# First attention: where the reciprocals, the zz products, v and the even maxima stand

## The edit

The Newton step writes the reciprocals back into their own bank of PSUM (4 or 5) in place of the SBUF tile `yneg`, and `zz` reads them there; the products with v that reuse these banks wait for `zz` instead of the Newton step. `zz` of the second half moves from the third column run of the next unit to the end of its second, straight behind the Newton step; `zz` of the first half moves to between the two maxima of the fifth run. Both projections of v stand in the fourth run. In each run TensorE does the even maximum run of the next unit ahead of the two score slots instead of between them. The first two maximum runs change places, as do the last two score slots, VectorE takes maximum 5 ahead of 4, and the q and k projections go ahead of the turn of the maxima. A wait of the router's constants, for 6 maxima in place of 5, is left out below.

```diff
...
         y0 = [rall, sb("y0b", [P, BLK])]
-        yneg = sb("yneg", [P, BLK])
         zr = [sb("zr0", [P, BLK]), sb("zr1", [P, BLK])]
...
                  (1, ((0, 0, 0, 512),)), (1, ((1, 0, 0, 512),)), (1, ((2, 0, 0, 512),)), (1, ((3, 0, 0, 512),)),
-                 (1, ((4, 0, 0, 512),)), (1, ((5, 0, 128, 384), (7, 384, 384, 128))), (1, ((6, 0, 256, 256),)))
+                 (1, ((4, 0, 0, 512),)), (1, ((6, 0, 256, 256),)), (1, ((5, 0, 128, 384), (7, 384, 384, 128))))
         NS = len(SLOTS)
         WIDTH = tuple(sum(piece[3] for piece in pieces) for _, pieces in SLOTS)
-        ADDED = (1, 3, 4, 5, 6, 7, 8, 9, 11, 12)
-        MASKED = {0: 1, 1: 3, 2: 4, 7: 5, 8: 7, 9: 8}
+        ADDED = (1, 3, 4, 5, 6, 7, 8, 9, 10, 12)
+        MASKED = {0: 1, 1: 3, 2: 4, 7: 5, 8: 6, 9: 8}
         NM = 8
...
 
-        MAX_RUNS = [((0, 0, 0), (2, 0, P)), ((1, 0, 0),), ((3, 0, 0),), ((4, 0, 0),), ((5, 0, 0),), ((6, 0, 0),), ((7, 0, 0),),
+        MAX_RUNS = [((1, 0, 0),), ((0, 0, 0), (2, 0, P)), ((3, 0, 0),), ((4, 0, 0),), ((5, 0, 0),), ((6, 0, 0),), ((7, 0, 0),),
                     ((4, 1, 0), (6, 1, P)), ((5, 1, 0),), ((7, 1, 0),)]
...
             elif r == 6:
-                pe.wait_ge(s_v, 2 * n + 1)
+                pe.wait_ge(s_mx, NR * n + 6)
                 if n == 1:
...
                     pe.wait_ge(s_v, 1)
+            elif k == 0:
+                pe.wait_ge(s_mx, NR * n + 7)
             else:
-                pe.wait_ge(s_mx, NR * n + (5, 7)[k])
+                pe.wait_ge(s_v, 2 * n + 1)
             for t in range(4):
...
             elif j > 1:
-                pe.wait_ge(s_mx, NR * (u + 1) + j)
+                pe.wait_ge(s_mx, NR * (u + 1) + (5 if j == 6 else j))
             bank = 2 * (j % 2)
...
                 else:
-                    pe.wait_ge(s_nw, 2 * u - 1)
+                    pe.wait_ge(s_zz, 2 * u - 1)
             elif j == 3 and not first:
-                pe.wait_ge(s_nw, 2 * u)
+                pe.wait_ge(s_zz, 2 * u)
             for t, at, o, wd in pieces:
...
                     mm = pe.matmul(banks[HP[h], 4 + half, o:BLK], v[:, w, t, HP[h]], pr[:, g % NRING, h, at:at + wd],
-                                   start=(t == 0), stop=(t == 4 * half + 2))
+                                   start=(t == 0), stop=(t == (2, 7)[half]))
             mm.then_inc(s_pv, 1)
...
             for i in range(NS // 2):
-                scores_pe(pe, u, w, 2 * i, first, last)
                 if not last:
                     max_pe(pe, n, x_, 2 * i)
+                scores_pe(pe, u, w, 2 * i, first, last)
                 scores_pe(pe, u, w, 2 * i + 1, first, last)
...
                     pv_pe(pe, u, w, 3, first)
+                elif i == 3:
+                    sums_pe(pe, u, 0)
                     if not last:
                         v_pe(pe, n, x_, bn, 0, 6)
-                elif i == 3:
                     if not first:
                         out_pe(pe, u - 1)
-                    sums_pe(pe, u, 0)
                     pv_pe(pe, u, w, 4, first)
-                    pv_pe(pe, u, w, 5, first)
                     if not last:
                         v_pe(pe, n, x_, bn, 1, 6)
+                    pv_pe(pe, u, w, 5, first)
                 else:
-                    if not last:
-                        turn_pe(pe, n, 0, 2)
                     if n < 2 * PAIRS - 1:
...
                         qk_pe(pe, n + 1, w, (n + 1) // PAIRS, 1)
+                    if not last:
+                        turn_pe(pe, n, 0, 2)
                     pv_pe(pe, u, w, 6, first)
...
                     z_act(act, u, 0)
-                    if not last:
-                        v_act(act, n, x_, 0, 6)
                 elif i == 3:
...
                     if not last:
+                        v_act(act, n, x_, 0, 6)
                         v_act(act, n, x_, 1, 6)
                 else:
-                    if not last:
-                        mrow_act(act, n, x_, 0, 2)
                     if n < 2 * PAIRS - 1:
...
                         hi_act(act, n + 1, w, 1)
+                    if not last:
+                        mrow_act(act, n, x_, 0, 2)
 
...
             dve.wait_ge(s_nt, k + 1)
-            dve.scalar_tensor_tensor(out=yneg[:, :], in0=banks[:, 4 + sbk, :], scalar=2.0, in1=y0[sbk][:, :],
+            dve.scalar_tensor_tensor(out=banks[:, 4 + sbk, :], in0=banks[:, 4 + sbk, :], scalar=2.0, in1=y0[sbk][:, :],
                                      op0=ALU.subtract, op1=ALU.mult).then_inc(s_nw, 1)
...
                     ins = dve.tensor_tensor(zz[odd * DH:(odd + 1) * DH, h, sbk * half:(sbk + 1) * half],
-                                            zr[sbk][HP[h], odd:BLK:2], yneg[HP[h], odd:BLK:2], ALU.mult)
+                                            zr[sbk][HP[h], odd:BLK:2], banks[HP[h], 4 + sbk, odd:BLK:2], ALU.mult)
             ins.then_inc(s_zz, 1)
...
                 if not last:
-                    max_dve(dve, n, 2 * i)
-                if i == 2 and not first:
-                    z_dve(dve, u - 1, 1)
+                    max_dve(dve, n, 2 * i if i != 2 else 5)
+                if i == 4:
+                    z_dve(dve, u, 0)
                 if not last:
-                    max_dve(dve, n, 2 * i + 1)
+                    max_dve(dve, n, 2 * i + 1 if i != 2 else 4)
                 if i == 0 and not last:
...
                         newton_dve(dve, u - 1, 1)
+                        z_dve(dve, u - 1, 1)
                 elif i == 2 and first:
...
                 elif i == 3:
+                    newton_dve(dve, u, 0)
                     if not first:
                         xacc_dve(dve, u - 1)
-                    newton_dve(dve, u, 0)
                 elif i == 4:
...
                         lo_dve(dve, n + 1, w, 1)
-                    z_dve(dve, u, 0)
 
...
```

More of the change, by code:

```diff
@@ L797, in router_const_pe @@
                 pe.wait_ge(s_fca, 1)
-                pe.wait_ge(s_mx, NR + 5)
+                pe.wait_ge(s_mx, NR + 6)
                 pe.matmul(banks[:, 7, BLK // 2:BLK // 2 + NE0], wpT[:, :], simk[:, :], start=True, stop=True).then_inc(s_fcp, 1)
```

## The computation

```python
q = jnp.einsum('bse,hde->bhsd', x, Wq) + bq[None, :, None, :]
k = jnp.einsum('bse,hde->bhsd', x, Wk) + bk[None, :, None, :]
v = jnp.einsum('bse,hde->bhsd', x, Wv) + bv[None, :, None, :]
scores = jnp.einsum('bhsd,bhtd->bhst', q, k) / scale
scores = jnp.where(causal[None, None], -jnp.inf, scores)
att = jax.nn.softmax(scores, axis=-1) / scale
z = jnp.einsum('bhst,bhtd->bhsd', att, v)
z = z.reshape(b, s, h * dh)          # without moving the heads behind the sequence
return z @ proj
```

## The kernel as it stood

| what | value |
|---|---|
| time, median of 3 (range) | 1251.79 us (1251.09 to 1256.2) |
| the profiled execution: time, span | 1252.09 us, 1250.3 us |
| busy over the span: PE, DVE, ACT, POOL | 1057.7, 789.5, 706.4, 565.5 us |
| from 60 to 680 us (the units): PE, DVE, ACT, POOL busy | 506.52, 415.94, 285.64, 369.66 us |
| the same stretch: mean granted clock of TensorE | 0.89 |
| chain that ended last, by engine | PE 51%, DVE 30%, issue 10% |
| chain, by line: zz L697 | 10%, the largest |
| one unit (402 to 441 us): PE, DVE busy | 31.97, 27.57 us |
| the same unit: zz on the chain | 409.01 to 411.72 us and 424.06 to 430.31 us, each time with maxima behind it |
| the same unit: 512-column matmuls of L443 | 0.39 to 0.50 us for two around 422 us, 0.43 us of chain for each pair around 433 us |

### Its profile

The page is one execution under the profiler, slowest core; times in us unless marked ns, Lnnn a source line. Parts: engine busy times, 40 slices in busy tenths (PEclk is TensorE's granted clock), DMA queues, the critical chain, the costliest instruction groups (busy, mean ns, idle before and its releaser), DMA issues.

```text
span 1250.3 us, 18772 instructions
## 1 busy us (share of the span) xinstructions
PE 1057.7 (85%) x6927; PEld 635.1 (51%) x6927; DVE 789.5 (63%) x1454; ACT 706.4 (56%) x1031; POOL 565.5 (45%) x482
## 2 busy tenths in 40 slices
PE   4878779787978788877976669999999939999998
PEld 3545445554655545544553632223322228878876
DVE  6766675767676776667655542223422158999998
ACT  3444444444544454444542248999999937665664
POOL 2355555556565665555665000000000015878876
PEclk9788898888888998889988669999999968999999
DMA  2000000000000000002000000000000000311210
GB/s 82 7 7 8 1 7 7 7 1 7 7 8 7 2 8 7 7 1 50 1 1 1 1 2 7 12 12 12 11 12 9 9 5 2 119 69 67 84 50 34
DMA packets 24928, 23.52 MB, mean 19 GB/s; under 512 B 17613, under 2 KB 20317, under 8 KB 23821
## 3 DMA queue, kind: packets, MB, share of 16 engines
q1 hardware_dynamic: 24844, 22.42, 6.3%
HBM read 19.20 MB, written 1.11 MB: 16 GB/s over the span
## 4 chain that ended last, share of the span: by engine, by line
PE 51%; DVE 30%; issue 10%; ACT 5%; SPq 1%; POOL 1%; DMA 1%; DVEq 0%; ACTq 0%; POOLq 0%
DVE zz L697 10%; PE banks L1054 9%; PE banks L469 7%; PE banks L1042 6%; DVE big L1359 5%; PE banks L443 3%; PE banks L396 3%; PE banks L339 3%; PE banks L488 3%; PE banks L477 2%; PE banks L449 2%; DVE banks L676 2%; PE banks L445 2%; PE banks L447 2%; DVE mxa L671 2%
## 5 line engine op out<-in xcount | busy, mean ns | idle before, releaser
L773 POOL TENSOR_TENSOR pacc<-pacc,prob 128x1024 f32<-128x1024 f32 (+3 forms) x160 | 280.3, 1752 | 123.7 <-ACT prob L569 114.0
L569 ACT ACTIVATE prob<-banks 128x1024 f32<-128x1024 f32 (+1 forms) x160 | 148.4, 939 | 216.0 <-PE banks L449 203.9
L1063 ACT ACTIVATE prob<-banks 128x1024 f32<-128x1024 f32 x256 | 238.7, 1099 | 21.4 <-PE banks L1042 21.4
L1392 POOL TENSOR_TENSOR big<-prob,big 128x512 fp32r<-128x512 f32 x108 | 165.0, 1547 | 59.7 <-ACT big L1342 33.2
L469 PE MATMUL banks<-prob,v 128*64 128x512 f32 (+3 forms) x768 | 146.9, 513 | 2.1 <-POOL prob L762 2.1
L443 PE MATMUL banks<-big 64*128 64x512 f32 (+3 forms) x384 | 81.2, 418 | 69.6 <-DVE mxa L671 69.6
L697 DVE TENSOR_TENSOR zz<-zr,yneg 64x256 f32<-64x256 f32 x128 | 138.5, 1082 | 1.4
L1054 PE MATMUL banks<-prob,v 128*32 128x512 f32 x1024 | 137.1, 608 | 0.8 <-DVE pacc L1071 0.3
L1348 ACT ACTIVATE prob<-banks,w 128x512 f32<-128x512 f32 x144 | 94.4, 685 | 71.5 <-PE banks L1310 71.3
L1008 POOL TENSOR_TENSOR wqkv<-wqkv 64x512 f32<-64x512 f32 x8 | 8.3, 1032 | 261.7 <-DVE wqkv L1004 261.7
L762 POOL TENSOR_SCALAR_AFFINE_SELECT prob<-prob 128x256 f32<-128x256 f32 x128 | 51.1, 411 | 147.1 <-ACT prob L569 147.1
(11 more groups left out here) (221 smaller groups left out, 1757.9 us busy)
## 6 DMA issues: line engine op xcount, KB each, us to landing
prob<-gate_rows SPq DMA_DIRECT2D x8, 1024.0 KB, 4.5
w<-in_experts SPq DMA_DIRECT2D x9, 514.0 KB, 3.6
wqkv<-in_wqkv SPq DMA_DIRECT2D x16, 193.0 KB, 2.4
x<-in_x SPq DMA_DIRECT2D x4, 256.0 KB, 4.1
zz<-pacc SPq DMA_DIRECT2D x64, 16.0 KB
wpr<-pacc SPq DMA_DIRECT2D x64, 16.0 KB
out<-x SPq DMA_DIRECT2D x4, 256.0 KB, 2.3
wpr<-in_wpr SPq DMA_DIRECT2D x1, 512.0 KB, 5.9
```

The costliest lines, as they stand in the source:

```text
L569: act.activation(pr[:, g % NRING, :, 0:wd], banks[:, 2 * (j % 2):2 * (j % 2) + 2, 0:wd], ACT.Exp, scale=SCALE0).then_inc(s_exp, 1)
L773: pool.tensor_tensor(pacc[:, half, :, o:BLK], pacc[:, half, :, o:BLK], p_[:, :, at:at + wd], ALU.add).then_inc(s_padd, 1)
L1063: act.activation(prob[:, n % NP1, :], banks[:, 2 * (n % 3):2 * (n % 3) + 2, :].rearrange("p b c -> p (b c)"), ACT.Exp, scale=2 * SCALE1).t ...
L1392: pool.tensor_tensor(act2[1][:, tb % 2, i, :], hid[:, tb % 2, i, :], act2[0][:, tb % 2, i, :], ALU.subtract).then_inc(s_hlP, 1)
```

## Timing with the edit

The kernel now needs 9.6% less time.

The changed kernel took 1134.15 us (median of 4, 1133.46 to 1134.97), the kernel before 1253.99 us beside it: a ratio of 0.904, 95% interval 0.901 to 0.907, so 119.8 us less. The forecast was 1167 us, with a range of 1140 to 1198 us.

What follows compares the result with a forecast made beforehand. TensorE was taken to set the pace in the first attention's units, with VectorE ending most of its idleness; 75 + 20 - 10 = 85 us gained gave 1167 us, 8 times in 10 between 1140 and 1198.

Steps and rivals of the forecast that it cites:

- 75 from waits removed: First attention's units: of 90.7 us that scores and q and k projections wait for maxima, 75 us counted as removed.
- 20 from the clock: First attention's units: shorter stalls keep the clock, 0.89 on average, nearer to full; 20 us of TensorE's 506 counted.
- 10 given back to new waits: First attention's units: slot products waiting on zz, and maxima now standing ahead of scores, put at 10 us.
- TensorE's waits for VectorE set the pace of the units: First attention's 16 units: TensorE busy 506.5 of 620 us, idle 113; VectorE, late through zz, ends most of that idleness.
- zz would take 0.40 to 0.45 us: zz with reciprocals in PSUM: 0.4 to 0.45 us whatever GpSimd does, from 1.08; about 83 us less VectorE work.
- the reciprocals cost the same to write in PSUM: VectorE's Newton step: it costs the same in PSUM.
- The strongest way to a slower time: zz keeps 1.08 us because zr stays in SBUF; 15 units each lose about 0.7 us net, ending at 1262 us.
- the even maxima ahead of their score slots would give VectorE slack: First attention's units: earlier even maxima give VectorE a whole pair of slots of lead, within the 75 us of waits.

## Review

### Why the kernel became faster by more than predicted

**The main cause.** In the kernel before, VectorE's zz multiplications had both operands in SBUF and ran beside GpSimd's additions, four of them taking 6.26 us in place of 1.7 in one unit; a row maximum stood behind them, and TensorE waited for it, 69.6 us over the units. The change ends this twice over: the reciprocals in PSUM make zz 0.42 us whatever GpSimd does, and zz of the second half has moved to where GpSimd is idle. With the operand alone the kernel took 1143.1 us, with the moves alone 1157.8 us, with both 1134.2 us, from about 1255. Each alone takes most of the gain, as both remove the same wait. The end of that wait also kept TensorE's clock up: of the 111.7 us that the units became shorter, 75.0 are idle time of TensorE and 36.7 are matmuls that run faster. That GpSimd's additions are what stretches zz was shown apart: cut to 8 columns, which leaves most of the row sums out, they left zz at 0.48 us with its operands in SBUF and in its old place.

The trace shows how it stretches: an addition ran from 427.51 to 430.03 us, and the last of the four zz, begun at 427.85, ended at 430.32, so one instruction of 0.42 us took 2.47. This agrees with the Trainium skill, "SBUF — State Buffer", section "Who interferes with whom", by which a VectorE instruction with two SBUF inputs contends with a GpSimd instruction that reads SBUF, the loser being blocked for the whole of the other.

**Point by point.** The prediction was 1167 us, a gain of 85 us: 75 from waits removed, 20 from the clock, 10 given back to new waits. The profiled executions are 117.7 us apart. Of the 32.7 us that the sum missed, 16.7 are the clock's, 10.0 the waits', and 6.0 lie outside the units.

- That TensorE's waits for VectorE set the pace of the units, and that zz was behind them: right. The 69.6 us that the scores and the 21.1 us that the q and k projections waited for maxima are gone; with the operand alone changed the first was gone too, and the second 7.4 us.
- That zz would take 0.40 to 0.45 us and VectorE 83 us less: right, 0.418 us and 85.0 us.
- That the reciprocals cost the same to write in PSUM: right, 0.70 us beside 0.69.
- Waits, 75 less 10, 65 us in net: too small by 10.0. TensorE's idle time in the units fell by 75.0 us. All 90.7 us of the old waits went, not 75, and new ones came to 14.5 us, not 10: 14.2 us of the maxima's matmuls for maxima, and 0.3 us of the products with v for zz. The latter are 14.1 us when zz stays in its old place with its operand in PSUM.
- **The step that failed is the clock's term.** That shorter waits would keep the clock up was right, but it was put at 20 us, and TensorE's busy time fell by 36.7 us, the granted clock in the units rising from 0.89 to 0.99. The trace before had what was needed to see more. After the waits of 5 us the pairs of matmuls started 0.43 us apart in place of 0.23, for some 4 us: an estimate from this spacing, nine pairs in 14 units at 0.2 us, is 25 us. That the long waits cost this was shown by putting them back: with four extra reductions in each of 15 units, TensorE waited 63.3 us more, its busy time rose by 22.7 us and the clock fell to 0.92.
- That estimate leaves out a second place. In nine of 14 units of the kernel before the clock also fell behind the wait of the q and k projections for a maximum, up to 1.5 us: the projections and the products with v of 384 columns took 101.3 us there, by the sum of their durations, and 87.8 us with the operand alone changed, 13.5 us less. The unit from 402 to 441 us is one of the five others: its clock is 0.96, above the mean of 0.89. Why the clock fell behind so short a wait, and not in every unit, stays open; with the moves alone, a wait of up to 1.5 us in each unit stood ahead of the maxima's matmuls, and the clock stayed at 0.99.
- The 6 us ahead of the units and behind them were in no term of the sum. They are busy time of TensorE, which fell by 43.2 us over the whole span. A part of them comes from where the stretches were cut, as the kernel before has 31 of its matmuls ahead of the first zz that the changed kernel has behind it; the rest is not explained.
- The strongest way to a slower time was that zz would stay at 1.08 us since its other operand stays in SBUF. It did not: one operand in PSUM was enough.
- That the even maxima ahead of their score slots would give VectorE slack: not shown. With the whole new order but zz in its old place and in SBUF, the kernel took 1246.7 us, 10 us less than before. The order pays through the place of zz: that one step moved in the old order gave 1187.2 us, and all the moves together, with zz in SBUF, 1157.8 us. So the other moves are worth some 28 us (97.8 less 69.8) once zz has moved; a part of that goes with zz itself, as GpSimd's addition then starts just after the last of the four has begun in place of just before. How much of it the even maxima give was not separated.

### What to carry to other kernels

When an instruction of VectorE has a mean far above its shortest, look at what GpSimd does beside it before counting its work; an operand in PSUM, where the value was made anyway, or a place where GpSimd is idle, may take the whole excess away, and doing both gives little more than one. The operand is the safer of the two: with that one step moved in the old order, four zz in SBUF took 3.92 us in place of 1.72, as an addition of GpSimd began 0.02 us ahead of the last of them. A long wait of TensorE costs the wait and the slow matmuls behind it: here 63.3 us of waits put back cost 84.5 us of time. Price the second part from the spacing of the matmuls behind such a wait, in several units and behind the shorter waits as well, not by a guess.

### What the runs showed of the hardware

- Beside GpSimd's work, zz with both operands in SBUF took from 0.406 to 2.642 us for the same 256 columns on 64 partitions; with one in PSUM it took from 0.402 to 0.426 us, 128 times.
- After a wait of TensorE of 5.5 us the pairs of 512-column matmuls started 0.43 us apart at a granted clock of 0.50, and otherwise 0.23 us apart at 1.00, the two levels of 1.2 and 2.4 GHz. In the changed kernel and with the operand alone changed, where the wait that comes in every unit was at most 1.0 us, the granted clock was 0.99 in the units. The Trainium skill, "TensorE: Matmul & The Clock Gate", section "What's actually happening", has the throttled level as the default that activity releases; the trace agrees in that the clock was at its lower level, 0.50, behind the long waits.
- An operand may free VectorE from GpSimd at no price of its own: reading every second reciprocal from PSUM took 0.42 us, as the same read from SBUF did with GpSimd idle.
